# A recurrent layer's masks, coefficients and next weights sent in small pieces instead of whole, and two weight blocks prepared earlier

**Profiler page.** One profiled execution on the slowest core, in us unless ns is written; L12 is line 12 of the kernel. 1 busy time (PEld: TensorE's weight loads), 2 busy tenths in 40 slices (PEclk: granted clock), 3 DMA queues, 4 the chain that ended last, 5 costly groups with the idle time before them and its releaser, 6 DMA issues. The chain is left out here.

```text
span 1070.3 us, 27851 instructions; the slowest of 8 cores (1049.8 to 1070.3 us)
## 1 busy us (share of the span) xinstructions
PE 817.7 (76%) x12111; PEld 588.8 (55%) x12111; DVE 714.7 (67%) x1582; ACT 425.5 (40%) x1062; POOL 115.6 (11%) x98
## 2 busy tenths in 40 slices
PE   4566547788794765938569889998997677999876
PEld 1111112323442455937449789988986456687654
DVE  4567665999584589977538868987885332445634
ACT  0000006862164653612135445554552134576544
POOL 0000010000002000000140000000000004674620
PEclk9899988799796888558769989999998568899978
DMA  9999920000102895000070211011000921235200
GB/s 274 322 342 343 341 93 0 0 0 1 48 1 73 213 229 162 1 2 4 0 245 5 66 60 39 25 46 58 5 5 8 337 113 47 91 130 205 80 1 2
DMA packets 17259, 107.39 MB, mean 100 GB/s; under 512 B 1985, under 2 KB 6513, under 8 KB 7281
## 3 DMA queue, kind: packets, MB, share of 16 engines
q1 hardware_dynamic: 17138, 105.62, 30.6%
HBM read 88.73 MB, written 0.11 MB: 83 GB/s over the span
## 5 line engine op out<-in xcount | busy, mean ns | idle before, releaser
L1601 PE MATMUL lstm_psG<-lstm_wi_less,lstm_xm 128*32 128x128 f32 x4096 | 147.6, 274 | 11.6 <-issue 10.9
L1612 PE MATMUL lstm_psG<-lstm_w,lstm_hT 128*32 128x128 f32 x4032 | 146.8, 277 | 6.1 <-issue 4.3
L1601 PEld LDWEIGHTS lstm_psG<-lstm_wi_less,lstm_xm 128*32 128x32 f32 x4096 | 122.9, 110 | 16.1 <-issue 14.3
L322 PE MATMUL emb_acc<-gene_ring 128*64 128x512 f32 x312 | 82.3, 655 | 63.3 <-DVE gene_ring L299 63.3
L299 DVE TENSOR_TENSOR gene_ring<-gene_ring 128x2048 f32<-128x2048 f32 x39 | 89.4, 2292 | 54.4 <-DMA gene_ring<-in_genes 54.3
L1612 PEld LDWEIGHTS lstm_psG<-lstm_w,lstm_hT 128*32 128x32 f32 x4032 | 114.3, 110 | 17.1 <-issue 7.2
L322 PEld LDWEIGHTS emb_acc<-gene_ring 128*64 128x64 f32 x312 | 20.5, 146 | 124.3 <-DVE gene_ring L299 98.2
L561 DVE TENSOR_TENSOR_SCAN mamba_state<-mamba_dA,mamba_du 128x1088 f32<-128x1088 f32 x32 | 74.3, 2399 | 0.1
L1420 ACT ACTIVATE lstm_cellt<-lstm_cell 128x128 f32<-128x128 f32 x128 | 39.7, 310 | 77.1 <-DVE lstm_cell L1522 77.1
L615 PE MATMUL mamba_psO<-mamba_state,mamba_wa 128*128 128x512 f32 x128 | 62.1, 612 | 9.6 <-DVE mamba_state L561 9.6
L1416 ACT ACTIVATE lstm_sig<-lstm_psG 128x256 f32<-128x256 f32 x128 | 49.2, 384 | 46.3 <-PE lstm_psG L1612 45.2
(11 more groups left out here) (466 smaller groups left out, 1526.1 us busy)
## 6 DMA issues: line engine op xcount, KB each, us to landing
gene_ring<-in_genes SPq DMA_DIRECT2D x39, 1120.0 KB, 16.7
group_w_ring<-in_g_w SPq DMA_DIRECT2D x8, 2048.0 KB, 11.5
delta_y_rolled<-delta_y SPq DMA_DIRECT2D x16, 896.0 KB, 5.5
group_ring<-in_g_qkv SPq DMA_DIRECT2D x8, 1224.5 KB, 8.8
lstm_w<-in_lstm SPq DMA_DIRECT2D x1, 2560.0 KB
lstm_w<-in_lstm SPq DMA_DIRECT2D x1, 2048.0 KB, 9.0
lstm_maskB<-lstm_mask_rows SPq DMA_DIRECT2D x1, 2048.0 KB, 12.9
lstm_maskB<-lstm_mask_rows SPq DMA_DIRECT2D x1, 1536.0 KB, 10.5
```

What stands on the lines that cost most here:

```text
L322: ins = nc.tensor.matmul(acc[half * ROWS:(half + 1) * ROWS, q * HALF:(q + 1) * HALF], rows[:, EMB + P:EMB_ROW], rows[:, lo:lo + HALF], sta ...
L1601: ins = mm(gate_rows(t % 2, g, j, chunk), rows, columns_of(WI, e, chunk), start=j == 0, stop=alone and j == MEMBERS - 1)
L1612: ins = mm(gate_rows(t % 2, g, j, chunk), rows, columns_of(w("wh"), e, chunk), start=False, stop=j == MEMBERS - 1)
```

**Starting point.**

| | us |
|---|---|
| time, median of 3 runs (1072.5 to 1076.09) | 1076.01 |
| the profiled execution's own time | 1072.05 |
| its span on the slowest core (core 7) | 1070.3 |
| spans of all 8 cores | 1049.8 to 1070.3 |
| first and last input matmul of the recurrence on core 7, start | 561.2, 811.5 |
| TensorE busy over the span | 817.7 (76%) |
| VectorE busy over the span | 714.7 (67%) |
| ScalarE busy over the span | 425.5 (40%) |

**Reference program.**

```python
S, B, I, O, H, E, K = (128, 32, 128, 128, 128, 8, 2)
def step(carry, xt):
    h, c = carry
    gates = xt @ Wi + h @ Wh + b
    i_, f_, g_, o_ = jnp.split(gates, 4, axis=-1)
    c = jax.nn.sigmoid(f_) * c + jax.nn.sigmoid(i_) * jnp.tanh(g_)
    h = jax.nn.sigmoid(o_) * jnp.tanh(c)
    return ((h, c), h @ Wo + bo)
...
top_vals, top_idx = jax.lax.top_k(logits, K)
rw = jax.nn.softmax(top_vals, axis=1)
mask = (top_idx.T[:, None, :] == jnp.arange(E)[None, :, None]).astype(x.dtype)
expert_x = (mask[..., None] * flat_x[None, None]).reshape(K, E, S_, B_, I_)
...
y = jnp.einsum('ken,nk,keno->no', mask, rw, out)
```

**Patch.** The far masks (steps 8 to 63) are sent in 14 pieces of 4 steps instead of two parts; the first two ahead of the loop, one more at every fourth step. The semaphore they count on becomes a pair that alternates. The coefficients go out to DRAM as before but are spread in four pieces of 4 tracks, at steps 48 to 51. The four layers' weights are loaded in pieces of at most 256 columns (32 pieces), one at each step that sends no mask. Two of the eight weight blocks are lessened ahead of the masks on TensorE and ScalarE, and the two small sigmoids of the coefficients come ahead of the other six on ScalarE.

```diff
--- before.py
+++ after.py
...
@@ -1316,8 +1317,10 @@
         NEAR_STEPS = 8
         NEAR = NEAR_STEPS * PLACES
         SET = HALF // NEAR
-        FAR = ((NEAR, HALF), (HALF, TOKENS))
-        FAR_ISSUE, TAIL_ISSUE = 12, 20
+        FAR_STEPS = 4
+        FAR = FAR_STEPS * PLACES
+        FAR_PIECES = (TOKENS - NEAR) // FAR
+        TAIL_STEP, TAIL_PIECE, COEF_STEP, COEF_TRACKS = 4, 256, STEPS - 16, 4
 
         def more(t):
 
@@ -1338,26 +1341,43 @@
                 half = slice(q * HALF, (q + 1) * HALF)
                 sp.wait_ge(s["mT"], q + 1)
                 sp.dma_start(mask_rows[:, half], maskT[:, half]).then_inc(s["kept" if q else "kept_near"], 16)
-            for part, (lo, hi) in enumerate(FAR):
-
-                if part == 0:
+
+            def far_masks(n):
+                cols = slice(NEAR + n * FAR, NEAR + (n + 1) * FAR)
+                if cols.stop <= HALF:
                     sp.wait_ge(s["kept_near"], 16)
                 else:
                     sp.wait_ge(s["kept"], 16)
-                    sp.wait_ge(h_row[0], FAR_ISSUE)
-                sp.dma_start(maskB[:, :, lo:hi],
-                             mask_rows[:, lo:hi].unsqueeze(0).broadcast_to([P, TRACKS, hi - lo])
-                             ).then_inc(s["rest"], 16)
+                sp.dma_start(maskB[:, :, cols], mask_rows[:, cols].unsqueeze(0).broadcast_to([P, TRACKS, FAR])
+                             ).then_inc(s_far[n % 2], 16)
+
+            def spread_coefficients(n):
+                tracks = slice(n * COEF_TRACKS, (n + 1) * COEF_TRACKS)
+                sp.dma_start(coefB[:, tracks, :, :].rearrange("p q r b -> p q (r b)"),
+                             coef_rows[tracks, :].unsqueeze(0).broadcast_to([P, COEF_TRACKS, P])
+                             ).then_inc(s["coefB"], 16)
+
+            far_masks(0)
+            far_masks(1)
             sp.wait_ge(s["coefT"], 1)
             sp.dma_start(coef_rows, coefT[:, :]).then_inc(s["coef_kept"], 16)
-            sp.wait_ge(s["coef_kept"], 16)
-            sp.dma_start(coefB[:, :, :, :].rearrange("p q r b -> p q (r b)"),
-                         coef_rows.unsqueeze(0).broadcast_to([P, TRACKS, P])).then_inc(s["coefB"], 16)
-
-            for i, name in enumerate(TAIL_COLS):
-                sp.wait_ge(h_row[0], TAIL_ISSUE + i * NEAR_STEPS)
-                sp.dma_start(c.tail[name][:, :], A[name]).then_inc(s["tail"], 16)
-            sp.wait_ge(s["tail"], 16 * len(TAIL_COLS))
+            pieces = [(name, lo, min(lo + TAIL_PIECE, columns(cols)[1])) for name, cols in TAIL_COLS.items()
+                      for lo in range(0, columns(cols)[1], TAIL_PIECE)]
+            sent = 0
+            for t in range(TAIL_STEP, COEF_STEP + TRACKS // COEF_TRACKS + FAR_STEPS):
+                sp.wait_ge(h_row[0], t)
+                if t % FAR_STEPS == 0:
+                    if 2 <= t // FAR_STEPS < FAR_PIECES:
+                        far_masks(t // FAR_STEPS)
+                elif sent < len(pieces):
+                    name, lo, hi = pieces[sent]
+                    sp.dma_start(c.tail[name][:, lo:hi], A[name][:, lo:hi]).then_inc(s["tail"], 16)
+                    sent += 1
+                if COEF_STEP <= t < COEF_STEP + TRACKS // COEF_TRACKS:
+                    sp.wait_ge(s["coef_kept"], 16)
+                    spread_coefficients(t - COEF_STEP)
+            assert sent == len(pieces)
+            sp.wait_ge(s["tail"], 16 * len(pieces))
 
         @block.gpsimd
         def _(pool):
@@ -1397,6 +1417,7 @@
                     a(WI[0:P - 1, e * GATES:(e + 1) * GATES], psG[0:P - 1, e % 4, :], ACT.Copy
                       ).then_inc(s["less"], 1)
 
+            lessened(0, 2)
             for q in range(2):
                 act.wait_ge(s["mps"], q + 1)
                 a(maskT[:, q * HALF:(q + 1) * HALF], psP[0:TRACKS, q, :], ACT.Copy).then_inc(s["mT"], 1)
@@ -1404,10 +1425,10 @@
                 act.wait_ge(s["near_ps"], f + 1)
                 a(maskB[:, f * SET:(f + 1) * SET, 0:NEAR], near_bank(f).rearrange("p (e n) -> p e n", n=NEAR), ACT.Copy
                   ).then_inc(s["near_act"], 1)
-            lessened(0, MOE)
             act.wait_ge(s["gap"], 1)
             for k, sign in ((0, -1.0), (1, 1.0)):
                 a(wt[:, k, :], ratio[:, 1, :], ACT.Sigmoid, scale=sign).then_inc(s["ratio"], 1)
+            lessened(2, MOE)
 
             def body(t, parity, first, last):
 
@@ -1466,9 +1487,9 @@
 
                 tracks = slice(g * TRACKS // GROUPS, (g + 1) * TRACKS // GROUPS)
                 places = slice(pair * 2 * PLACES, (pair + 1) * 2 * PLACES)
-                for part, (lo, _) in enumerate(FAR):
-                    if g == 0 and places.start == lo:
-                        dve.wait_ge(s["rest"], 16 * (part + 1))
+                if g == 0 and places.start >= NEAR and (places.start - NEAR) % FAR == 0:
+                    n = (places.start - NEAR) // FAR
+                    dve.wait_ge(s_far[n % 2], 16 * (n // 2 + 1))
                 v.tensor_tensor(
                     xm[0:P - 1, pair % 2, :, tracks, :].rearrange("p s q b -> p q s b"),
                     maskB[0:P - 1, tracks, places].rearrange("p q (s b) -> p q s b", s=2),
@@ -1506,7 +1527,7 @@
                 if row >= 0:
                     dve.wait_ge(s["own_rows"], t + 2)
                     if row == 0:
-                        dve.wait_ge(s["coefB"], 16)
+                        dve.wait_ge(s["coefB"], 16 * (TRACKS // COEF_TRACKS))
                     v.tensor_tensor(hsel[:, :, row, :], coefB[:, :, row, :],
                                     rows.rearrange("p g (q b) -> p (g q) b", b=PLACES), ALU.mult
                                     ).then_inc(s["hsel"], 1)
@@ -1557,6 +1578,8 @@
                     mm(psG[:, e % 4, :], w("less"), w("wi")[:, e * GATES:(e + 1) * GATES], start=True, stop=True
                        ).then_inc(s["lessps"], 1)
 
+            pe.wait_ge(s["wi"], 16)
+            lessen(0, 2)
             pe.wait_ge(s["mask"], 1)
             for i in range(TILES):
                 ins = tr(psP[0:TRACKS, i // 4, i % 4 * P:(i % 4 + 1) * P],
@@ -1571,8 +1594,7 @@
                     ins = mm(near_bank(f)[:, e * NEAR:(e + 1) * NEAR], one_hot[:, q:q + 1].broadcast_to([TRACKS, P]),
                              maskT[:, 0:NEAR], start=True, stop=True)
                 ins.then_inc(s["near_ps"], 1)
-            pe.wait_ge(s["wi"], 16)
-            lessen(0, MOE)
+            lessen(2, MOE)
 
             def own_coefficients():
                 pe.wait_ge(s["near_dve"], 2)
```

More of the change, by code:

```diff
@@ L1300, in lstm_experts @@
         names = ("w", "large", "x", "xps", "xT", "logit", "gap", "ratio", "mask", "coef", "mps", "mT", "kept", "kept_near",
-                 "rest", "one_hot", "near_ps", "near_dve", "near_act", "coefps", "coefT", "coef_kept", "coefB", "wi", "lessps", "less", "zero",
+                 "one_hot", "near_ps", "near_dve", "near_act", "coefps", "coefT", "coef_kept", "coefB", "wi", "lessps", "less", "zero",
                  "hsel", "out", "ord", "own", "own_tile", "mine", "tail", "own_rows")
@@ L1306, in lstm_experts @@
             for k in ("xm", "gates", "forget", "cand", "gates_read", "cell_in", "cell_new", "cell_tanh", "h_row", "h_T"))
+        s_far = [c.sem(f"lstm_far{n}") for n in range(2)]
         block = st.enter_context(nc.Block())
```

**After the run.** Slower: a run takes 6.8% more time than it did.

The changed kernel took 1151.48 us (median of 4 runs, 1142.15 to 1175.82) against 1076.05 us before (median of 4 runs, one more than the table had): a ratio of 1.0677, with a 95% interval of 1.0605 to 1.0749, so 6.8% slower. One of the four runs was disturbed and is not in the ratio. The profiled execution took 1152.76 us, and its slowest core, again core 7, spans 1151.0 us.

The account below looks back on a forecast made before the run. The prediction took the chain of recurrent steps, with TensorE nearly full, as the bound. It summed 12 + 1.7 - 3.6, about 10 us off 1076, to 1066 us, 8 times in 10 between 1056 and 1078.

Parts of the forecast that it names:

- What bounds the stage: In the recurrent steps, their chain sets the time, TensorE is nearly full (20.00 us of 20), and large transfers delay its instructions.
- The step that failed: During the steps, each mask piece lands in under 5 us, with about 0.3 us of stall in some of 12.
- The term of 3.6 us: Cost of small TensorE stalls at the 12 mask pieces sent during the steps, estimated 0.3 us each.
- The way to the other side: Transfer time goes by packets: 12 pieces cost 2.67 us each, 32 us against 14 saved, 1094 us; slower had chance 0.13.
- 12 us of stalls given back: In the recurrence: 8.2 us at the second mask part, 2.67 us at the last weights, about 1 us at others.
- 1.7 us for the earlier lessening: Before step 0, lessening two of eight blocks early saves 1.7 us, at most a quarter of 8.86 us.

**Why the prediction was wrong.**

Forecast were 1066 us and a gain of about 10 us; the kernel took 1151.48 us, against 1076.05 us.

**The main cause.** Cutting the masks' transfer from two parts into 14 pieces kept 2,048 packets in each piece, one for every pair of the 16 tracks and 128 partitions, and so made 28,672 of 4,096. Behind each such transfer TensorE's next instructions came late: with a piece in flight no instruction packet was seen for 9.5 us, where one came every 4 us or so otherwise, and TensorE then stood still for 3.6 to 7.7 us at each of the twelve pieces sent during the steps (65.8 us together), and for 13.95 us behind the first two. With the same pieces made contiguous, 128 packets each, the kernel took 1059.54 us, 92 us less, and no stall of the steps was over 1.2 us; with the masks alone in 14 scattered pieces in the kernel before it took 1168.21 us (one run).

**What bounds the stage: right.** The forecast said that TensorE is nearly full in the steps and that large transfers break its rate by holding up its instructions. The trace bears this out: each of the twelve stalls ends 2.2 to 2.5 us after an instruction packet of TensorE's begins.

**The step that failed** is the sentence that a mask piece would stay under 5 us, with an estimated stall of 0.3 us each, 3.6 us in all. It rested on the spread of the coefficients, taken as 2,048 packets of 512 B landing in 4.9 us. That transfer is contiguous for each partition and has far fewer: in the window of its flight the trace of before counts 144 packets of that queue in all, for 1.05 MB, 16 of them under 512 B and the other 128 of 8 KB. The row that did have 2,048 packets was the mask part itself, 12.9 us for 2,048 KB. Scattered mask packets went at 209 per us at 1,024 B and 230 per us at 128 B, so an eighth of the bytes saved little: a piece of 256 KB took 10.3 us to land, not under 5 us. The term of 3.6 us measured 65.8 us, as the twelve stalls themselves. The difference between scattered and contiguous pieces is 92 us, with the stall behind the first two pieces and the slower clock in it.

**The way to the other side** named in the forecast, that a transfer's time goes by its packets and not its bytes, is what happened. It was priced too low, at 1094 us: 2.67 us for each of 12 pieces, where the stalls took 5.5 us each (65.8 / 12). The price came from a load of weights that lands in 6.2 us, not from the mask part with its 12.9 us and its stall of 4.79 us; and it left out the first two pieces, which are not hidden ahead of the steps (the 13.95 us), and the clock.

**The clock** made it worse. The changed kernel's stretches by the clock around the second stall:

```profile
core 7: us, PE busy (x) PEld busy (x) DVE busy (x) ACT busy (x) POOL busy (x), PEclk, DMA share, GB/s
...
601.00:604.00 3.00, 3.00 (x120) 3.00 (x115) 2.36 (x9) 1.59 (x7) 0.00 (x0) 1.00 0.15 25
604.00:607.00 3.00, 0.36 (x14) 0.10 (x4) 1.95 (x7) 0.74 (x4) 0.00 (x0) 1.00 0.18 29
607.00:610.00 3.00, 0.00 (x0) 0.00 (x0) 0.00 (x0) 0.00 (x0) 0.00 (x0) 0.82 0.30 63
610.00:612.50 2.50, 0.49 (x12) 0.49 (x15) 0.00 (x0) 0.00 (x0) 0.00 (x0) 0.50 0.24 76
```

TensorE idles, the granted clock falls from 1.00 to 0.50 (2.4 to 1.2 GHz), and the first matmuls after the stall run at the lower level. Over the recurrence TensorE's busy time rose by 22.2 us, beside 71.7 us more idle time.

**The savings: right in kind, and near in size as far as measured.** The forecast counted 12 us of stalls given back and 1.7 us for the earlier lessening (the subtraction in two of the eight experts' weight blocks, moved ahead of the masks), 13.7 us. With contiguous pieces the kernel is 1074.56 - 1059.54 = 15.0 us faster than before by the medians; the ratio's interval allows 7.6 to 28.0 us. Of the two, the lessening was sized too low: from the issue of the mask rows to the first input matmul 11.5 us became 7.2 us, 4.3 us less. Two of eight blocks left that stretch, and the other 12 matmuls took 5.42 us, 0.45 us each, where the 16 took 8.86 us, 0.55 us each. The granted clock was 1.00 in the stretch of the 12 and 0.80 in that of the 16. TensorE had been busy for all of the 8 us up to 544 us, with the moved matmuls among them. In the kernel before it had been idle for 3.5 of the 4 us up to 548 us. With the masks in their two old parts and everything else changed, 5.2 us of it were left (1069.34 us), for TensorE then stood still for 6.01 us behind the first large part, which the earlier start of the steps had laid bare, and for 7.80 us behind the second, where it was 4.79 us before.

**Where the rest of the difference lies.** The recurrence is 93.8 us longer, the profiled span 80.7 us. The lead-in, from the issue of the mask rows to step 0, gave back 4.3 us. Another 4.7 us lie ahead of the mask rows, and of these 4.5 us were there already when the layer's first transposes ran, before anything that the change touches (534.57 against 539.03 us). The layer's start moves as much among the other kernels' profiles (mask rows issued at 542.36 to 549.71 us). The last 4.1 us lie behind the recurrence and are not traced to a cause.

**What to carry to other kernels.**

Before a transfer is cut into pieces, count its packets and not only its bytes: here a packet was one contiguous run in one partition. A cut that shortens every run, as this one did, leaves each piece with as many packets as the whole had, and multiplies the total. Lay the data out so that each piece is one run for each partition: here that made the whole change worth 15.0 us where it had cost 75.4 us. And where an engine works through long straight code, a transfer's length matters even to engines that need none of its data: look for "issue" idle time that ends just after an instruction packet.

**What the runs showed of the hardware.**

- TensorE's instruction packets of 16,384 B came one in about 3.8 us, one for each step, and none came for 9.5 us while 2,000 scattered packets were on their way, though the DMA engines were busy for only 16.8% of that time. The Trainium skill, "Runtime: NRT & Kernel Launch", "Instruction fetch mechanics", says that an engine's instruction memory is refilled in 16 KiB blocks ahead of use and that the cost of a boundary is "mostly hidden". The packet size and the hiding agree with the trace where nothing scattered is in flight; behind a scattered transfer the measurement differs, by up to 13.95 us for one stall.
- TensorE had little in hand: at the twelve mask pieces it came to a stop 5.9 to 7.1 us after its last instruction packet began, and went on 2.2 to 2.5 us after the next. So the gap between two instruction packets, less the usual 3.8 us, is the stall to within about 1 us: gaps of 11.6, 12.3 and 8.0 us (from 598.1, 644.9 and 670.3 us on) go with stalls of 7.65, 7.74 and 4.40 us.
- Scattered packets of a broadcast from DRAM went at 209 per us at 1,024 B and at 230 per us at 128 B, that is 9 to 10 us for 2,048. The time that a packet takes on a DMA engine is another matter. By the shares, 88.3% of 16 engines for 8.6 us over 1,797 packets is 68 ns, and 16.8% for 9.5 us over 2,013 packets is 13 ns, a ratio of 5.3. The Trainium skill, "DMA: Bandwidth & Descriptors", "Why small descriptors are slow (HBM only)", puts the penalty at about 3 cycles for each packet (11 instead of 8 for 256 B). Worked out from its figures, an estimate: 128 B would take 4 + 3 = 7 cycles and 1,024 B 32 + 3 = 35, a ratio of 5. The trace agrees for the time on the engine (5.3), but the time of the whole transfer did not follow it: with small packets the engines stood idle for 83% of the window, and what set the pace is not shown.
- What holds the instruction packets back, the descriptors' making or an order among queues, is not settled: the trace shows their order and not the place where they wait. That q8's packets are TensorE's is inferred from their size and pace, too, and from the stalls that end just behind them.
